# Second attention: output product in three F32R passes, and its result added to the rows in memory by DMA

**Profiler page.** How to read it: one execution, slowest core, us unless ns; L and a number is a source line. 1 busy time by engine, 2 the same in 40 slices (tenths; PEclk the granted TensorE clock), 3 DMA queues, 4 the chain that set the end, 5 groups by cost and what they waited for, 6 DMA issues and landing times. The chain is left out here.

```text
span 2735.9 us, 37062 instructions
## 1 busy us (share of the span) xinstructions
PE 2378.3 (87%) x11745; PEld 1591.5 (58%) x11746; DVE 1368.9 (50%) x2585; ACT 805.9 (29%) x1530; POOL 1015.9 (37%) x1311
## 2 busy tenths in 40 slices
PE   6999999997799995999999689898648876888886
PEld 4566666664577774444444556666436553666664
DVE  5666666655543432222223397887946662222222
ACT  4545454552332321111112223232133330111110
POOL 1211212111112122455555354654317775444443
PEclk9999999998899998999999899999868886999998
DMA  3000000000555444555555201100034432899995
GB/s 108 1 32 31 31 31 15 15 16 32 151 109 79 115 63 126 115 89 89 91 90 83 65 31 47 38 31 31 16 132 116 131 116 84 221 252 247 252 258 113
DMA packets 137781, 252.77 MB, mean 92 GB/s; under 512 B 34464, under 2 KB 44064, under 8 KB 137696
## 3 DMA queue, kind: packets, MB, share of 16 engines
q1 hardware_dynamic: 79712, 120.94, 16.3%
q0 software_dynamic: 35584, 64.69, 12.9%
q10 hardware_dynamic: 22400, 66.07, 8.0%
HBM read 167.66 MB, written 83.98 MB: 92 GB/s over the span
## 5 line engine op out<-in xcount | busy, mean ns | idle before, releaser
L1314 PE MATMUL c_up<-w,c_xgT 128*128 x576 | 273.7, 598 | 1.6 <-ACT c_xgT L1341 1.6
L414 ACT ACTIVATE a_w<-a_sc,a_shift 128x256 f32<-128x256 f32 (+3 forms) x512 | 229.1, 534 | 147.3 <-PE a_sc L327 143.7
L257 POOL TENSOR_TENSOR a_carrier<-a_shift 128x1 f32<-128x1 f32 x128 | 42.1, 329 | 520.9 <-ACT a_w L414 520.9
L2129 POOL DMA_INDIRECT table<-e_token_now,e_slot_now x192 | 190.3, 991 | 58.7 <-issue 58.7
L1665 PE MATMUL d_qkv_p<-wq_h,d_xnT_h 128*128 128x512 f32 x368 | 162.2, 441 | 15.8 <-POOL d_xnT_l L1607 15.8
L1314 PEld LDWEIGHTS c_up<-w,c_xgT 128*128 128x128 f32 x576 | 104.6, 192 | 107.4 <-issue 107.4
L1687 PE MATMUL d_op<-d_wo,d_aoT 128*128 128x512 f32 x256 | 123.4, 627 | 30.8 <-ACT d_aoT L1755 30.8
L1666 PE MATMUL d_qkv_p<-wq_l,d_xnT_h 128*128 128x512 f32 x368 | 148.4, 403 | 0.0
L1667 PE MATMUL d_qkv_p<-wq_h,d_xnT_l 128*128 128x512 f32 x368 | 148.4, 403 | 0.0
L1299 PE MATMUL c_yp<-w,c_hT 128*128 x288 | 137.1, 599 | 5.3 <-DMA w<-in_w_down_dram 4.2
L1237 POOL TENSOR_TENSOR c_carrier<-ident 128x1 f32<-128x1 f32 x144 | 69.3, 481 | 191.8 <-DMA x<-c_y,c_ids 94.8
(11 more groups left out here) (340 smaller groups left out, 5896.3 us busy)
## 6 DMA issues: line engine op xcount, KB each, us to landing
wg_ring<-in_w_gate_dram ACTq DMA_DIRECT2D x56, 384.0 KB, 4.0
wu_ring<-in_w_up_dram ACTq DMA_DIRECT2D x56, 384.0 KB, 5.3
wd_ring<-in_w_down_dram ACTq DMA_DIRECT2D x56, 384.0 KB, 6.7
x<-a_xt SPq DMA_DIRECT2D x8, 1024.0 KB, 4.3
b_xt<-x SPq DMA_DIRECT2D x8, 1024.0 KB, 5.6
rows<-b_xn SPq DMA_DIRECT2D x8, 1024.0 KB, 5.5
x<-b_xt SPq DMA_DIRECT2D x8, 1024.0 KB, 12.4
d_xt<-x SPq DMA_DIRECT2D x32, 256.0 KB, 2.8
```

The source lines that it names most:

```text
L414: nc.scalar.activation(w[:, s % W_RING, r, P * kc:SEQ], sc[:, r, P * kc:SEQ], ACT.Relu, bias=shift[:], scale=ATTN_SCALE).then_inc(sc_taken, 1)
L1314: ins = pe.matmul(up[:, p, :], xgT[:, p, P * c:P * (c + 1)], w13[:, bass.ds(e * CC + c, 1), :].rearrange("p a f -> p (a f)"), start=(c == ...
L2129: nc.gpsimd.indirect_dma_start(table, bass.IndirectOffsetOnAxis(ap=slot_now[:, at, i, k:k + 1], axis=0), token_now[:, at, i:i + 1], None, ...
```

**Starting point.**

| | before |
|---|---|
| median of 3 runs | 2743.8 us (2738.8 to 2746.65) |
| profiled execution | 2737.68 us, span 2735.9 us |
| mean granted TensorE clock | 0.93 |
| PE / DVE / ACT / POOL busy, whole span | 87% / 50% / 29% / 37% |
| 1560 to 1620 us: PE / DVE / POOL busy, clock | 60.00 / 57.42 / 30.86 us, 1.00 |
| 1680 to 1740 us: PE / DVE / POOL busy, clock | 59.75 / 53.92 / 34.92 us, 1.00 |
| 1740 to 1800 us: PE / DVE / POOL busy, clock | 53.36 / 45.90 / 32.17 us, 0.91 |
| 1920 to 1980 us: PE / DVE / POOL busy, clock | 38.00 / 58.50 / 24.45 us, 0.83 |

**Reference program.**

```python
x = x + _L1_attn_ref(_layernorm(x), weight_qkv, weight_out)

def _L1_attn_ref(x, weight_qkv, weight_out):      # l = 8, n = 512, 16 heads of 32
    qkv = jnp.einsum('lne,fe->lnf', x, weight_qkv)
    q, k, v = jnp.split(qkv, 3, axis=-1)
    ...
    attn = jnp.einsum('lnhd,mnhd->nhlm', q, k)
    attn = jnp.where(causal, attn, -jnp.inf)
    attn = jax.nn.softmax(attn, axis=-1)
    out = jnp.einsum('nhlm,mnhd->lnhd', attn, v).reshape(l, n, e)
    return jnp.einsum('lne,fe->lnf', out, weight_out)
```

**Modification.** The output weights are cut into a high and a low F32R half at the start of the stage (ACT and DVE), and the turned attended tile likewise (ACT the high half, DVE the low half). The output product is then twelve F32R matmuls instead of four F32 ones. It is placed one tile later in PE's queue. Its result is copied by ACT to a small buffer, and a DMA that GpSimd starts adds it to the rows in memory, in place; the next stage reads the same tensor. The rows in SBUF need a ring of 8 tiles instead of 16, and the turned tile gets a second PSUM bank. The number of DVE's operations in a tile is unchanged: the addition of the output is replaced by the subtraction for the low half, at the same place in its queue.

```diff
-        w_o = sb("d_wo", [P, CC, C])
+        wo_h, wo_l = (sb(f"d_wo_{n}", [P, CC, C], F32R) for n in "hl")
...
-        xt = sb("d_xt", [P, X_SIDES * POS, C])
+        xt = sb("d_xt", [P, POS, C])
...
+        w_o = prod[:, 0:CC, :]
...
-        aoT = sb("d_aoT", [P, 2, C])
+        aoT_h, aoT_l = (sb(f"d_aoT_{n}", [P, 2, C], F32R) for n in "hl")
+        yo = sb("d_yo", [P, 2, C])
 
         qkv_p = ps("d_qkv_p", [P, 3, C])
         xp = ps("d_xp", [P, C])
-        ap = ps("d_ap", [P, C])
+        ap = ps("d_ap", [P, 2, C])
...
-                if least(ch, l, X_SIDES * POS):
-                    sp.wait_ge(x_stored[r], (sem_use(ch, l) - X_SIDES * POS // X_SEMS + 1) * 16)
+                if least(ch, l, POS):
+
+                    sp.wait_ge(xn_ready, number(ch, l) - POS + 1)
                 sp.dma_start(x_tile(ch, l), rows(x2, ch, l)).then_inc(x_loaded[r], 16)
-
-            def store(ch, l):
-                r = l % X_SEMS
-                sp.wait_ge(o_taken, number(ch, l) + 1)
-                if least(ch, l, X_SEMS):
-                    sp.wait_ge(x_stored[r], sem_use(ch, l) * 16)
-                sp.dma_start(rows(x3, ch, l), x_tile(ch, l)).then_inc(x_stored[r], 16)
...
+            def add(ch, l):
+                pool.wait_ge(o_taken, number(ch, l) + 1)
+                nc.gpsimd.dma_start(rows(x2, ch, l), yo[:, l % 2, :], accum_op=ALU.add).then_inc(o_added[l % 2], 16)
+
             def chunk(ch, which):
                 for l in range(POS):
                     if least(ch, l, 2):
                         add_rows(*later(ch, l, -2))
+                    if least(ch, l, LAG + 2):
+                        add(*later(ch, l, -LAG - 2))
...
-                    pe.wait_ge(aoT_ready, n)
+                if least(ch, l, 2):
+                    pe.wait_ge(aoT_ready, n - 1)
                 for c in range(CC):
-                    ins = pe.transpose(ap[:, P * c:P * (c + 1)], ao[:, l % Q_RING, P * c:P * (c + 1)], ident[:])
+                    ins = pe.transpose(ap[:, l % 2, P * c:P * (c + 1)], ao[:, l % Q_RING, P * c:P * (c + 1)], ident[:])
                 ins.then_inc(a_turned, 1)
 
             def output(ch, l):
                 n = number(ch, l)
                 pe.wait_ge(aoT_ready, n + 1)
                 if not least(ch, l, 1):
-                    pe.wait_ge(w_o_loaded, 16)
+                    pe.wait_ge(w_o_split, 1)
                 if least(ch, l, 2):
                     pe.wait_ge(o_taken, n - 1)
+                out = op[:, l % 2, :]
                 for c in range(CC):
-                    ins = pe.matmul(op[:, l % 2, :], aoT[:, l % 2, P * c:P * (c + 1)], w_o[:, c, :],
-                                    start=(c == 0), stop=(c == CC - 1))
+                    rows = slice(P * c, P * (c + 1))
+                    high, low = aoT_h[:, l % 2, rows], aoT_l[:, l % 2, rows]
+                    pe.matmul(out, high, wo_h[:, c, :], start=(c == 0), stop=False)
+                    pe.matmul(out, high, wo_l[:, c, :], start=False, stop=False)
+                    ins = pe.matmul(out, low, wo_h[:, c, :], start=False, stop=(c == CC - 1))
...
-                    if lagged:
-                        output(*later(ch, l, -LAG))
+                    if least(ch, l, LAG + 1):
+                        output(*later(ch, l, -LAG - 1))
 
             turn_x(0, 0)
             pe.wait_ge(qkv_split, len(QKV_PIECES))
             chunks(pe, chunk)
             for l in range(POS - LAG, POS):
                 turn_a(CHUNKS - 1, l)
-                output(CHUNKS - 1, l)
+                output(CHUNKS - 1, l - 1)
+            output(CHUNKS - 1, POS - 1)
...
-                nc.scalar.copy(aoT[:, l % 2, :], ap[:]).then_inc(aoT_ready, 1)
+                nc.scalar.copy(aoT_h[:, l % 2, :], ap[:, l % 2, :]).then_inc(aoT_high, 1)
+
+            def take_output(ch, l):
+                n = number(ch, l)
+                act.wait_ge(o_full, n + 1)
+                if least(ch, l, 2):
+
+                    act.wait_ge(o_added[l % 2], (ch * (POS // 2) + l // 2) * 16)
+                nc.scalar.copy(yo[:, l % 2, :], op[:, l % 2, :]).then_inc(o_taken, 1)
 
             def chunk(ch, which):
                 for l in range(POS):
+                    if least(ch, l, LAG + 2):
+                        take_output(*later(ch, l, -LAG - 2))
...
+            act.wait_ge(w_o_loaded, 16)
+            nc.scalar.copy(wo_h[:], w_o).then_inc(w_o_high, 1)
             chunks(act, chunk)
+            take_output(CHUNKS - 1, POS - LAG - 2)
             for l in range(POS - LAG, POS):
                 take_a(CHUNKS - 1, l)
+                take_output(CHUNKS - 1, l - 1)
+            take_output(CHUNKS - 1, POS - 1)
...
-            def take_output(ch, l):
-                dve.wait_ge(o_full, number(ch, l) + 1)
-                dve.tensor_tensor(x_tile(ch, l), x_tile(ch, l), op[:, l % 2, :], ALU.add).then_inc(o_taken, 1)
+            def attended_low(ch, l):
+
+                dve.wait_ge(aoT_high, number(ch, l) + 1)
+                dve.tensor_tensor(aoT_l[:, l % 2, :], ap[:, l % 2, :], aoT_h[:, l % 2, :].bitcast(F32), ALU.subtract)\
+                    .then_inc(aoT_ready, 1)
...
-                        take_output(*later(ch, l, -LAG))
+                        attended_low(*later(ch, l, -LAG))
...
+            dve.wait_ge(w_o_high, 1)
+            dve.tensor_tensor(wo_l[:], w_o, wo_h[:].bitcast(F32), ALU.subtract).then_inc(w_o_split, 1)
             chunks(dve, chunk)
             for l in range(POS - LAG, POS):
-                take_output(CHUNKS - 1, l)
-
-
+                attended_low(CHUNKS - 1, l)
```

More of the change, by code:

```diff
@@ L1403 @@
 LOAD_LEAD = 8
-X_SIDES = 2
 X_SEMS = 4
@@ L1407, with second_attention @@
 Q_RING = 4
-def second_attention(nc, finished, ident, x2, x3, w_out, wq_h, wq_l, qkv_split):
+def second_attention(nc, finished, ident, x2, w_out, wq_h, wq_l, qkv_split):
     with ExitStack() as ctx:
@@ L1456, in second_attention @@
         x_loaded = [sem(f"d_x_loaded{k}") for k in range(X_SEMS)]
-        x_stored = [sem(f"d_x_stored{k}") for k in range(X_SEMS)]
+        o_added = [sem(f"d_o_added{k}") for k in range(2)]
         var_ready = sem("d_var_ready")
@@ L1471, in second_attention @@
         a_turned = sem("d_a_turned")
+        aoT_high = sem("d_aoT_high")
         aoT_ready = sem("d_aoT_ready")
+        w_o_high = sem("d_w_o_high")
+        w_o_split = sem("d_w_o_split")
         o_full = sem("d_o_full")
@@ L1536, in x_tile @@
         def x_tile(ch, l):
-            return tile_row(xt, (ch % X_SIDES) * POS + l)
+            return xt[:, l, :]
         def rows(x, ch, l):
@@ L1547, in load @@
                     sp.wait_ge(x_loaded[r], sem_use(ch, l) * 16)
-                if least(ch, l, X_SIDES * POS):
-                    sp.wait_ge(x_stored[r], (sem_use(ch, l) - X_SIDES * POS // X_SEMS + 1) * 16)
+                if least(ch, l, POS):
+                    sp.wait_ge(xn_ready, number(ch, l) - POS + 1)
                 sp.dma_start(x_tile(ch, l), rows(x2, ch, l)).then_inc(x_loaded[r], 16)
-            def store(ch, l):
-                r = l % X_SEMS
-                sp.wait_ge(o_taken, number(ch, l) + 1)
-                if least(ch, l, X_SEMS):
-                    sp.wait_ge(x_stored[r], sem_use(ch, l) * 16)
-                sp.dma_start(rows(x3, ch, l), x_tile(ch, l)).then_inc(x_stored[r], 16)
             def chunk(ch, which):
                 for l in range(POS):
-                    if least(ch, l, LAG):
-                        store(*later(ch, l, -LAG))
                     if exists(*later(ch, l, LOAD_LEAD)):
@@ L1567, in _ @@
                 load(0, l)
-            sp.dma_start(w_o[:], w_out.rearrange("(c p) o -> p c o", p=P)).then_inc(w_o_loaded, 16)
+            sp.dma_start(w_o, w_out.rearrange("(c p) o -> p c o", p=P)).then_inc(w_o_loaded, 16)
             for l in range(X_SEMS, LOAD_LEAD):
@@ L1573, in _ @@
                 sp.sem_clear(s)
[L1574 to L1578, removed]
+            for ch in range(CHUNKS):
+                chunk(ch, "")
         @block.gpsimd
@@ L1640, in _ @@
                 add_rows(CHUNKS - 1, l)
+            for l in range(POS - LAG - 2, POS):
+                add(CHUNKS - 1, l)
+            for k in range(2):
+                pool.wait_ge(o_added[k], 16 * (TILES // 2))
         @block.tensor
@@ L1672, in turn_a @@
                 outputs_ready(pe, ch, l)
-                if least(ch, l, 1):
-                    pe.wait_ge(aoT_ready, n)
+                if least(ch, l, 2):
+                    pe.wait_ge(aoT_ready, n - 1)
                 for c in range(CC):
-                    ins = pe.transpose(ap[:, P * c:P * (c + 1)], ao[:, l % Q_RING, P * c:P * (c + 1)], ident[:])
+                    ins = pe.transpose(ap[:, l % 2, P * c:P * (c + 1)], ao[:, l % Q_RING, P * c:P * (c + 1)], ident[:])
                 ins.then_inc(a_turned, 1)
@@ L2765, in program @@
     x2 = nc.dram_tensor("x2", [ROWS, C], F32).ap()
-    x3 = nc.dram_tensor("x3", [TOKENS, C], F32).ap()
```

(4 more changed lines are left out.)

**Effect.** Run time went up by 0.52%.

The changed kernel took 2756.35 us (median of 6 runs, 2752.55 to 2763.88), the kernel before 2743.05 us (6 runs, 2733.75 to 2748.55): 13.3 us slower, ratio 1.0052, 95% interval 1.0029 to 1.0075.

A forecast was written before the change was run, and what follows sets the result against it. PE and DVE were taken to bound the second attention in turns. Terms of -10 + 6 + 3 + 6 + 2 = +7 us were taken as +5 us, giving 2749 us, range 2731 to 2764 us.

The forecast's parts named there:

- likeliest outcome: Whole kernel: time within 0.3% of before, chance 0.43; faster by over 0.3% had 0.22, slower by over 0.3% 0.35.
- the forecast's own best case: Deeper lag and second PSUM bank take stalls from PE, clock stays up, nearly all 20 us arrive, tail costs 5: 2729 us.
- the gain: Second attention's output product: 0.6 us a tile less on PE, 20 us over 32 tiles, half of it, 10 us, arriving.
- tail term: End of the second attention: tile 5's low half behind all DVE's attention, then three products; PE ends 6 us later.
- an accumulating DMA started by GpSimd may add a microsecond to the last store: Last output of the second attention: the adding DMA lengthens its store by about 1 us.
- twelve passes take about 5 us: Last products of the second attention: at the lower clock the twelve F32R passes of a product take about 5 us.
- a cost of a microsecond for cutting the weights: Start of the second attention: cutting the output weights into halves costs about 1 us.
- the tighter link: Three chunk ends: product needs DVE's low half behind the scores, one tile tighter than before; 2 us each, 6 us.
- GpSimd's issue: Chunk ends: GpSimd issues a DMA ahead of the low half PE waits for; about 1 us each, 3 us.

**Why the prediction held in its range and was off in its terms.**

Forecast were +5 us on 2744 us and a range of 2731 to 2764 us; measured were +13.3 us and 2756.35 us. The range held, the likeliest outcome (within 0.3%) did not: the loss is 0.52%. The terms had come to +7 us, of which +5 was taken without a reason given. The range is 33 us wide, and its lower end of 2731 us leaves out the 2729 us of the forecast's own best case. That the result lies in it is in part luck: the gain was taken at more than twice its size, and the end of the stage came to its length by other ways than those that were forecast.

**Main cause.** The end of the stage became 10.6 us longer (26.6 to 37.3 us from DVE's last maximum of scores to the next stage's first statistics). With only the last five outputs of the stage sent out the old way, added by DVE and stored by SyncE's queue, the kernel took 2748.3 us instead of 2756.35, and this stretch 30.0 us. It has three parts:

- 5.0 us for the way out. From taking out the last output to the next stage it was 3.2 us and is 8.2 us. 2.7 us of this is a DRAIN of GpSimd's queue, the instruction that ends the stage there: it takes 2.66 us and starts only when the last addition has landed, so from that landing to the next stage it is 3.15 us, against 0.49 before. It is 3.15 us in all four kernels whose last outputs GpSimd issues, and 0.42 us in the two where SyncE's queue takes the last five. Another 2.2 us is the transfer: the last addition landed 4.17 us after its issue (the median of all is 4.1 us), the last store of the same 256 KB by SyncE's queue 2.01 us. The Trainium skill, "DMA: Bandwidth & Descriptors", section "Anatomy of one DMA — SWDGE (gpsimd) path", gives such a transfer a fixed 2.0 us and its bytes at 436 GB/s, by which 256 KB would take an estimated 2.6 us; the trace has 4.1 us for one that also adds, and it decides.
- 4.1 us for a queue order: GpSimd issued the additions of tiles 3 and 4 behind the sums of tile 7, and ACT, with two places for outputs, waited 9.84 us for the first, the turned tile 7 behind it. With the additions issued ahead of those sums the stretch fell from 37.3 to 33.2 us.
- the rest, 1.5 us as the difference. With the last five outputs sent out the old way, where both parts above are gone, the stretch was still 3.3 us longer than before; so the parts overlap, and the rest lies between 1.5 and 3.3 us. Three products behind DVE's low halves, where there were two, are its likely source; no run shows it by itself.

**The prediction's tail term, 6 us and about 1 for the last store.** Measured were 10.6 us together. Here its step "an accumulating DMA started by GpSimd may add a microsecond to the last store" failed: it was 5.0 us, by the longer transfer and the DRAIN behind it. The 6 us were for PE ending later, because the low half of tile 5 comes behind all of DVE's attention and three products follow it at the lower clock. The last output was taken out 23.2 us after DVE's last maximum of scores instead of 17.9, 5.3 us later, but that this is near 6 is luck. Three products did follow the low halves; but two of them ran at 0.23 us a pass and the third began at 0.43 and ended at 0.23, so "twelve passes take about 5 us" was too dear. With GpSimd's additions issued ahead of the last sums the last output came only 1.3 us later than before. The other 4 us are the order of GpSimd's queue against ACT's two places, which was not foreseen.

**The gain, 20 us of PE's work, half of it to arrive.** The work was sized right: 12.07 us from tile to tile at full clock instead of 12.71, 0.64 us each. The half was not. In the stretches from three rows to eight, DVE's maxima came 0.5, 0.8, 0.7 and 1.5 us closer together in the four chunks, 3.5 us in all, and 0.8 us more at the start, where a cost of a microsecond for cutting the weights had been forecast; so 4.3 us and not 10. DVE was busy for 357.2 of the 420 us from 1560 to 1980 us (57.70 of 60 in the last window) and PE for 363.3: where DVE sets the pace, PE's time saved is waited away. PE's waits for DVE's low half alone are 43.4 us from 1560 to 1920 us.

**The chunk ends, 6 us for the tighter link and 3 us for GpSimd's issue.** Together measured 8.4 us, as follows: from eight rows to two 0.7, 0.6 and 0.8 us, from two rows to three 0, 2.3, 2.0 and 2.0 us. The wait at the link is shown: PE stood idle 6.34 us at one chunk end for the low half behind DVE's scores, and the product, which before had run under the scores, came behind them. Moving the low half ahead of DVE's scores took PE's wait for it from 43.4 to 4.0 us and the body from 459.7 to 456.1 us; the kernel's time did not show it (2756.4 against 2756.35 us). The same edit changed which operations of DVE and POOL meet, as told below, so how much of the 3.6 us is the link's is not shown. GpSimd's issue did not come ahead of a low half that PE waited for: PE no longer waited for POOL's low half at all. What it did may be the 0.7 us: POOL's subtraction fell behind the issue and into DVE's, which took 0.97 instead of 0.29 us. The Trainium skill, "SBUF — State Buffer", section "SBUF: two separate sides", says that GpSimd and a DVE operation with two inputs from SBUF take turns at a shared pair of ports, one instruction at a time. The trace agrees: 12 of DVE's 28 subtractions of the maximum ran beside POOL's subtraction, and they average 507 ns over all 28 against 242 before. That is 7.4 us of DVE's time in the whole stage, more than the whole loss of the body, and no term of the prediction had it. With the low half ahead of the scores the average was 287 ns, but DVE's products of q and k, slowed by POOL's sums, took 7.9 us more in all: the meeting had moved. What it costs the kernel's time is argued and not measured.

**The body in sum.** -10 + 6 + 3 and a microsecond at the start made 0; measured were -4.3 + 8.4 = +4.1 us. The term that failed is the half of PE's 20 us that was to arrive. With the outputs moved but the product left in F32 the body took 451.4 us, against 455.6 before: the move by itself gains 4.2 us. It takes an operation of 0.68 us a tile from DVE, which is the likely reason, though the second PSUM bank and the product's later place came with it. The three passes, with their low half on DVE, give back 8.3 us though they shorten PE's work by 0.64 us a tile. With the low half moved ahead of the scores and the last five outputs sent out the old way, both in one kernel, it took 2745.0 us, 1.1 us over before (ratio 1.0008, 0.9990 to 1.0027): the loss was gone, and no gain had come.

**What stays open.** How the 8.3 us divide between the link, DVE's extra operation and the meetings of DVE with POOL. And whether a microsecond or so comes from the last stage: the kernel before, with its rows stored into the tensor they were read from as its one edit, took 2745.3 us beside 2743.9, ratio 1.0009 (0.9993 to 1.0025).

**What to carry to other kernels.**

Where two engines take turns at setting the pace, shortening one of them is worth only its own turns, and the price of the help counts most where it lands on the other: here 0.64 us a tile saved on PE against 0.68 us a tile and a new link on DVE. Cost the last items of a stage by themselves: a slower way out that is hidden all through the loop is paid in full before the next stage. Let the last transfers leave by a queue whose closing DRAIN is short: GpSimd's took 2.66 us behind the last landing, SyncE's 0.01 us. When outputs leave through a small ring, see where their DMA issues stand in the issuing queue once the loop's order ends.

**What the runs showed of the hardware.**

An addition to memory of 256 KB issued by GpSimd landed after 4.1 us (median; 3.8 to 5.4) and held POOL for 0.91 us (median), where a plain store by SyncE's queue landed after 2.0 us. A DRAIN of GpSimd's queue behind the last addition took 2.66 us in each of four kernels; where the stage's last transfers were on SyncE's queue, GpSimd's took 1.38 to 3.39 us but ran beside other work, and SyncE's own 0.01 us. A pause of PE of 6.34 us was followed by ten steps of 0.43 us and more from pass to pass (granted clock 0.50) before they returned to 0.23 us; so such a wait cost about 2 us beyond its own length. After a pause of 3.63 us in the kernel before twelve passes were as slow. Another pair shows from POOL's side how it takes turns with DVE: at the same chunk end an operation on one column, 128x1, which takes 0.19 us alone, took 2.33 us beside DVE's multiplication of 2.29 us.

```profile
1763.88 2.29 DVE L1870 TENSOR_TENSOR d_part<-d_v,d_e 128x2048 f32<-128x2048 f32 x1 [0.19 <-DVE d_e L1859]
1763.89 2.33 POOL L1592 TENSOR_TENSOR d_scaled<-d_mean_var,d_rstd 128x1 f32<-128x1 f32 x1
```
